# Part of the second stage run inside the last rounds of the first, with other load orders

## The diff under test

- A class Front holds stage B's buffers and steps for norm, transposition, convolution, projections and their copies, one function per engine and pair. Stage A calls them for pairs 0 and 1 inside its last rounds; stage B keeps pairs 2 and 3, interleaved with absolute(0), rotate_q(0) and choices(0).
- The moments are taken pair by pair, and GpSimd's power for them too. The preparation of the weights goes into stage A's first two rounds.
- SyncE loads x and the context of pair 0 first. The first matmuls and ScalarE wait for five transfers rather than seven and the context; ScalarE runs one small Exp early.
- SyncE moves the key parts back and issues the clearing writes at the end of stage A's block rather than in stage B's.
- The PSUM banks are allocated once for both stages; some buffers of stage A now lie in those of the routing.

```diff
+class Front:
+    def __init__(f, sb, sem, shared):
...
+    def moments_of_pair(f, nc, link, stats, g):
+        for b in (2 * g, 2 * g + 1):
+            last = nc.vector.bn_aggr(f.mv[:, b, :], stats[:, b, :])
+        link(last)
+        return nc.vector.tensor_scalar(f.vare[:, 2 * g:2 * g + 2], f.mv[:, 2 * g:2 * g + 2, 1], EPS, None, ALU.add)
...
+    def project(f, nc, qg, kv, wa, wb, l):
+        g, j = l // 2, l % 2
+        for c in range(2):
+            nc.tensor.matmul(qg[:, 0:400], f.xc[:, g % 2, c, j, :], wa[:, c, :], start=(c == 0), stop=(c == 1))
+        for c in range(2):
+            last = nc.tensor.matmul(kv[:, 0:384], f.xc[:, g % 2, c, j, :], wb[:, c, :], start=(c == 0), stop=(c == 1))
+        return last
+    def take_projections(f, nc, qg, kv, l):
+        nc.scalar.activation(f.Q[:, l, :], qg[:, 0:P], ACT.Silu)
+        nc.scalar.activation(f.G[:, l, :], qg[:, P:P + T], ACT.Silu)
+        nc.scalar.copy(f.D[:, l, :], qg[:, 384:400]).then_inc(f.s_qgd, 1)
+        nc.scalar.copy(f.KV[:, l, :], kv[:, 0:384]).then_inc(f.s_kv, 1)
...
 stage_a, sync
-            sp.dma_start(X[:, 0:2, :], x[0:2].rearrange("b p t -> p b t")).then_inc(sx, 16)
-            sp.dma_start(X[:, 2:NB, :], x[2:NB].rearrange("b p t -> p b t")).then_inc(sx, 16)
+            sp.dma_start(X[:, 0:2, :], x[0:2].rearrange("b p t -> p b t")).then_inc(sx[0], 16)
+            sp.dma_start(C[:, 0:2, :], ctx_in[0:2].rearrange("b p t -> p b t")).then_inc(sw, 16)
+            sp.dma_start(X[:, 2:NB, :], x[2:NB].rearrange("b p t -> p b t")).then_inc(sx[1], 16)
+            sp.dma_start(C[:, 2:NB, :], ctx_in[2:NB].rearrange("b p t -> p b t")).then_inc(sc_, 16)
...
+            sp.wait_ge(shared.s_kd, 16 * 8)
+            for j, part in enumerate(KPART):
+                sp.dma_start(shared.KS[16 * j:16 * (j + 1), :, :, :], shared.kd[:, part, :, :, :]).then_inc(shared.s_kin, 16)
...
+            for j, rows in [(j, shared.XG[i]) for i in range(2) for j in range(3)] + [(2, shared.YD[0]), (2, shared.YD[1])]:
+                sp.dma_start(rows[P * per * j:P * per * (j + 1), :].rearrange("(p t) d -> p t d", p=P), zeros...).then_inc(shared.s_zeroed, 16)
 stage_a, gpsimd
+            def rstd_of_pair(g):
+                pool.wait_ge(s_mv, 3 + g)
+                pool.tensor_tensor(front.rstd[:, 2 * g:2 * g + 2], front.vare[:, 2 * g:2 * g + 2], half[:, 0:2], ALU.pow).then_inc(s_rstd, 1)
...
                 pool.tensor_tensor(X[:, 2 * i:2 * i + 2, :], xa[:, :, :], C[:, 2 * i:2 * i + 2, :], ALU.add).then_inc(s_x1, 1)
+                if i >= 1:
+                    rstd_of_pair(i - 1)
+            rstd_of_pair(NP - 1)
 stage_a, scalar
-            act.wait_ge(sw, 7 * 16)
+            act.wait_ge(s_id, 3)
+            nc.scalar.activation(warm[:, :], half[:, 0:1], ACT.Exp)
+            act.wait_ge(sw, 5 * 16)
...
+            normed(0)
+            take_pT(NP - 1)
+            previous(0)
+            relu(NP - 2)
+            attended(NP - 1)
+            silu(0)
+            normed(1)
+            take_projections(0)
+            previous(1)
+            take_projections(1)
+            relu(NP - 1)
+            silu(1)
+            take_projections(2)
+            take_projections(3)
 stage_a, vector (weights(0) ahead of maxima(0); weights(1) and weights(2) after maxima(0) and maxima(1))
+                if i == 3:
+                    new_stats(0)
+                    moments_of_pair(0)
+            shift_of_pair(0)
+            layer_norm(NP - 2)
+            take_pT(NP - 1)
+            conv(0)
+            moments(NP - 1)
+            add_x(NP - 2)
+            new_stats(1)
+            moments_of_pair(1)
+            shift_of_pair(1)
+            layer_norm(NP - 1)
+            conv(1)
+            add_x(NP - 1)
+            new_stats(2)
+            moments_of_pair(2)
+            new_stats(3)
+            moments_of_pair(3)
 stage_a, tensor
+            mean_over_rows(NP - 2)
+            attend(NP - 1)
+            turn(0)
+            values(NP - 1)
+            project_out(NP - 2)
+            project(0)
+            mean_over_rows(NP - 1)
+            turn(1)
+            project(1)
+            project_out(NP - 1)
+            project(2)
+            project(3)
 stage_b, scalar
+            normed(2)
+            normed(3)
+            previous(2)
+            silu(2)
+            weight_of_choice(0)
+            previous(3)
+            silu(3)
+            for l in range(4, L):
+                take_projections(l)
 stage_b, vector
+            shift_of_pair(2)
+            shift_of_pair(3)
             absolute(0)
             rotate_q(0)
+            conv(2)
             choices(0)
+            conv(3)
 stage_b, tensor
+            turn(2)
+            project(4)
+            turn(3)
+            project(5)
+            project(6)
+            project(7)
```

More of the change, by code:

```diff
@@ L201, in ranks, with shift_of_pair, normed, turn @@
     last.then_inc(r.s_rank, 1)
+class Front:
+    def __init__(f, sb, sem, shared):
+        L, H, DV = NB, 16, 16
+        f.rwd = sb("b_rwd", [P, H, DV])
+        f.wtmp = sb("b_wtmp", [P, 2, T])
+        f.wmean = sb("b_wmean", [P, 2, H])
+        f.lp1 = sb("b_lp1", [P, L, H])
+        f.mv = sb("b_mv", [P, L, 2])
+        f.vare = sb("b_vare", [P, L])
+        f.rstd = sb("b_rstd", [P, L])
+        f.shift = sb("b_shift", [P, L])
+        f.xn = sb("b_xn", [P, 2, 2, T])
+        f.XP = sb("b_XP", [P, 2, L + 1, P])
+        f.y = sb("b_y", [P, 2, 2, P])
+        f.xc = sb("b_xc", [P, 2, 2, 2, P])
+        f.Q = sb("b_Q", [P, L, P])
+        f.G = shared.WD0
+        f.D = sb("b_D", [P, L, H])
+        f.KV = shared.SHW[:, :].rearrange("p (l n) -> p l n", l=L)
+        f.s_lp, f.s_wd, f.s_shift = sem("b_consts"), sem("b_weights_ready"), sem("b_shift")
+        f.s_xn, f.s_t, f.s_xt, f.s_y, f.s_xc, f.s_p = (sem("b_" + n) for n in ("xn", "transposed", "prev_sb", "conv", "xc", "proj"))
+        f.s_qgd, f.s_kv = sem("b_qgd_sb"), sem("b_kv_sb")
+    def moments_of_pair(f, nc, link, stats, g):
[3 more added lines that the diff above has]
+        return nc.vector.tensor_scalar(f.vare[:, 2 * g:2 * g + 2], f.mv[:, 2 * g:2 * g + 2, 1], EPS, None, ALU.add)
+    def shift_of_pair(f, nc, g):
+        ls = slice(2 * g, 2 * g + 2)
+        return nc.vector.scalar_tensor_tensor(f.shift[:, ls], f.mv[:, ls, 0], -1.0, f.rstd[:, ls], ALU.mult, ALU.mult)
+    def normed(f, nc, X, g):
+        for j in range(2):
+            l = 2 * g + j
+            last = nc.scalar.activation(f.xn[:, g % 2, j, :], X[:, l, :], ACT.Identity, bias=f.shift[:, l:l + 1], scale=f.rstd[:, l:l + 1])
+        return last
+    def turn(f, nc, banks, ident, g):
+        for c in range(2):
+            for j in range(2):
+                last = nc.tensor.transpose(banks[c][:, j * P:(j + 1) * P], f.xn[:, g % 2, j, c * P:(c + 1) * P], ident[:, :])
+        return last
+    def previous(f, nc, banks, cw, g):
+        for c in range(2):
+            last = nc.scalar.activation(f.XP[:, c, 1 + 2 * g:3 + 2 * g, :], banks[c][:, 0:256].rearrange("p (l b) -> p l b", l=2), ACT.Copy, scale=cw[:, c, 0:1])
+        return last
+    def conv(f, nc, banks, cw, g):
+        for c in range(2):
+            last = nc.vector.scalar_tensor_tensor(f.y[:, c, :, :], banks[c][:, 0:256].rearrange("p (l b) -> p l b", l=2), cw[:, c, 1:2],
+                                                  f.XP[:, c, 2 * g:2 * g + 2, :], ALU.mult, ALU.add)
+        return last
+    def project(f, nc, qg, kv, wa, wb, l):
+        g, j = l // 2, l % 2
+        for c in range(2):
+            nc.tensor.matmul(qg[:, 0:400], f.xc[:, g % 2, c, j, :], wa[:, c, :], start=(c == 0), stop=(c == 1))
+        for c in range(2):
+            last = nc.tensor.matmul(kv[:, 0:384], f.xc[:, g % 2, c, j, :], wb[:, c, :], start=(c == 0), stop=(c == 1))
+        return last
+    def take_projections(f, nc, qg, kv, l):
[3 more added lines that the diff above has]
+        nc.scalar.copy(f.KV[:, l, :], kv[:, 0:384]).then_inc(f.s_kv, 1)
@@ L235, in stage_a @@
         prec = sb("prec", [P, 2, 4])
-        pr = sb("pr", [P, 2, 4, T])
-        pn = sb("pn", [P, 4, T])
-        pT = sb("pT", [P, 4, T])
+        pr = route.XN[:, :, :].rearrange("p (a k) t -> p a k t", a=2)
+        pn, pT = (route.XT[:, c, :, :].rearrange("p (k u) n -> p k (u n)", u=2) for c in range(2))
         tx = sb("tx", [P, T])
+        warm = sb("warm", [P, 1])
         tstat = sb("tstat", [P, 6])
@@ L250, in stage_a @@
         ksp, kr = shared.ksp, sb("kr", [P, 2, T])
-        PS = [stack.enter_context(nc.psum_tensor(f"ps{i}", [P, 512], F32)) for i in range(8)]
-        sx, sc_, sw = sem("x_in"), sem("ctx_in"), sem("w_in")
+        PS = shared.PS
+        front = shared.front
+        shared.n_zero_dmas = 8
+        cw, wa, wb = shared.cw, shared.wa, shared.wb
+        sx, sc_ = [sem("x_in0"), sem("x_in1")], sem("ctx_in_late")
+        sw, sw2 = sem("w_in"), sem("w_in_late")
         s_id = sem("ident_ready")
@@ L333, in split @@
```

(186 more changed lines are left out.)

156 lines of the change are left out of this document (51 added, 105 removed).

## The computation

```python
x = x + _L0_xattn_ref(_layernorm(x), ctx, theta, phi, g, gamma, beta, out)   # stage A
x = x + _L0_ffn_ref(_layernorm(x), conv_w, Wq, Wk, Wv, Wg, router_w, Wout)   # stage B
x = x + _L1_xattn_ref(_layernorm(x), ctx, ctx, gamma)                        # stage C
x = x + _L1_ffn_ref(_layernorm(x), router, experts, shared experts)          # stage D

def _L0_xattn_ref(input1, input2, ...):          # input1: normed x, input2: ctx
    theta_x = einsum('ld,bdt->btl', theta_w, input2) + theta_b
    phi_x = einsum('ld,bdt->blt', phi_w, input1) + phi_b
    p = softmax(einsum('btl,bls->bts', theta_x, phi_x))
    g_x = einsum('ld,bdt->btl', g_w, input1) + g_b
    t_x = einsum('bts,bsl->blt', p, g_x)
    h = relu(norm over (l, t) of t_x * ln_gamma + ln_beta)
    return einsum('ol,blt->bot', out_w, h) + out_b + input2

def _L0_ffn_ref(x, ...):                         # the sequence is the 8 positions of dim 0
    x_prev = x shifted by one position
    x = silu(x_prev * conv_w[:, 0] + x * conv_w[:, 1])
    q, k, v, g = silu(x @ Wq), x @ Wk, x @ Wv, x @ Wg     # q and k are then rotated
    # the router picks one of two choices per head from v; position l attends to
    # earlier positions with the same choice; head norm, gate silu(g), then @ Wout
```

## Baseline

| what | before |
|---|---|
| time, median of 3 runs | 456.88 us |
| profiled execution | 452.61 us |
| span of the trace | 451.0 us |
| PE busy (share of span) | 306.3 us (68%) |
| DVE busy | 260.2 us (58%) |
| ACT busy | 131.4 us (29%) |
| POOL busy | 125.0 us (28%) |
| the first matmul begins | 15.31 us |
| last addition into X of stage A begins | 78.72 us |
| VectorE's absolute(0) of stage B begins | 106.06 us |

### One profiled run, no edit

One profiled execution on the slowest core, in us unless ns is written; L12 is line 12 of the kernel. 1 busy time (PEld: TensorE's weight loads), 2 busy tenths in 40 slices (PEclk: granted clock), 3 DMA queues, 4 the chain that ended last, 5 costly groups with the idle time before them and its releaser, 6 DMA issues. The chain is left out here.

```text
span 451.0 us, 6346 instructions
## 1 busy us (share of the span) xinstructions
PE 306.3 (68%) x2204; PEld 198.7 (44%) x2204; DVE 260.2 (58%) x579; ACT 131.4 (29%) x269; POOL 125.0 (28%) x169
## 2 busy tenths in 40 slices
PE   0665654199628760262589979698498998959882
PEld 0343332155316650110345546346376776746352
DVE  3265544516999957862368886568426643447144
ACT  0153310556320110010356656220026443414110
POOL 1724223403300006000001020047770003730472
PEclk9987856589788986555589999889879999998997
DMA  8201700898999900699143400295699994994333
GB/s 260 90 0 14 136 1 0 105 128 170 384 353 339 300 0 2 125 162 121 15 144 143 144 4 3 78 416 218 211 413 349 363 307 139 318 356 152 129 103 98
DMA packets 59717, 76.62 MB, mean 170 GB/s; under 512 B 5227, under 2 KB 55147, under 8 KB 57859
## 3 DMA queue, kind: packets, MB, share of 16 engines
q1 hardware_dynamic: 43171, 53.27, 40.1%
q10 hardware_dynamic: 13120, 13.47, 12.1%
q0 software_dynamic: 3392, 9.44, 6.3%
HBM read 41.37 MB, written 34.70 MB: 169 GB/s over the span
## 5 line engine op out<-in xcount | busy, mean ns | idle before, releaser
L1206 DVE TENSOR_REDUCE c_nm<-pm 128x2 f32<-128x512 f32 x64 | 41.0, 684 | 29.2 <-PE pm L1274 28.6
L1171 ACT ACTIVATE c_pT<-c_pe 128x1024 f32<-128x1024 f32 x32 | 32.7, 1024 | 40.1 <-PE c_pe L1293 40.1
L1524 POOL DMA_INDIRECT expert_rows_in<-XN,d_slots x32 | 31.9, 996 | 15.8 <-issue 15.8
L1293 PE MATMUL c_pe<-c_QS,KS 99*128 99x256 bf16 x128 | 20.9, 289 | 16.0 <-DMA c_QS<-max_parts 16.0
L962 PE MATMUL b_po<-WGU,ident 128*128 128x256 f32 x72 | 21.5, 452 | 14.0 <-DVE WGU L885 12.6
L1274 PE MATMUL pm<-KS,c_QS 96*128 96x256 bf16 x128 | 26.8, 322 | 5.9 <-DMA c_QS<-q_parts 3.2
L1812 PE MATMUL pm<-ident,d_xg 128*128 128x128 f32 x144 | 22.0, 302 | 10.5 <-DMA d_xg<-expert_rows_in 10.5
L962 PEld LDWEIGHTS b_po<-WGU,ident 128*128 128x128 f32 x72 | 15.7, 228 | 19.7 <-DVE WGU L885 15.5
L1701 DVE TENSOR_TENSOR d_sgs<-d_pgu,d_sgs 128x256 f32<-128x256 f32 x18 | 7.6, 425 | 28.1 <-ACT d_sgs L1579 28.0
L1820 PE MATMUL d_pgu<-d_WGU,d_xgT 128*64 128x128 f32 x384 | 23.6, 276 | 0.2 <-issue 0.2
L1132 POOL TENSOR_TENSOR c_nmr<-c_nmT,c_nms 16x128 f32<-16x128 f32 x8 | 3.3, 417 | 73.2 <-ACT c_nmT L1161 73.2
(11 more groups left out here) (283 smaller groups left out, 671.6 us busy)
## 6 DMA issues: line engine op xcount, KB each, us to landing
expert_rows_in<-b_zeros SPq DMA_DIRECT2D x6, 2048.0 KB, 16.7
d_xg<-expert_rows_in SPq DMA_DIRECT2D x18, 512.0 KB, 6.9
expert_rows_out<-d_hs ACTq DMA_DIRECT2D x16, 512.0 KB, 5.4
d_WGU<-w_gu_dram SPq DMA_DIRECT2D x3, 2048.0 KB, 10.9
expert_rows_out<-b_zeros SPq DMA_DIRECT2D x2, 2048.0 KB, 17.4
KS<-k_parts SPq DMA_DIRECT2D x6, 512.0 KB
d_WD<-w_down_turned_dram SPq DMA_DIRECT2D x3, 1024.0 KB, 13.3
c_QS<-q_parts ACTq DMA_DIRECT2D x6, 384.0 KB, 13.2
```

The source lines that it names most:

```text
L1171: nc.scalar.activation(pT[:, b % 2, u // 2, 4 * (u % 2):4 * (u % 2) + 4, :], PE2[u % 2][:, :].rearrange("p (h q) -> p h q", h=4), ACT.Exp, ...
L1206: nc.vector.tensor_reduce(nm[:, b % 2, h, :], PM[h % 2][:, :].rearrange("p (c l) -> p c l", c=NC), X_AXIS, ALU.max, negate=True).then_inc( ...
L1293: last = nc.tensor.matmul(PE2[u % 2][:, k * T:(k + 1) * T], KS[0:ROWS + 3, b, h0 + k, c * P:(c + 1) * P], QS[0:ROWS + 3, b, h0 + k, :], st ...
L1524: pool.indirect_dma_start(out=XG[hh][:, :], out_offset=bass.IndirectOffsetOnAxis(ap=slots[:, hh, i:i + 1], axis=0), in_=XN[:, HB * hh + i ...
```

## Measured

New time over old: 1.0364, so slower.

| what | before | after |
|---|---|---|
| time, median | 456.62 us (4 runs) | 473.25 us (4 runs, 470.95 to 476.13) |
| ratio after to before, 95% interval | | 1.0364 (1.0298 to 1.043) |
| profiled execution, span | 452.61, 451.0 us | 470.95, 469.3 us |
| last addition into X of stage A begins | 78.72 us | 81.34 us |
| VectorE's absolute(0) begins | 106.06 us | 124.22 us |

A forecast was written before the change was run, and what follows sets the result against it. Engine-to-engine chains set the pace until the first choice weights can be formed, then VectorE. 22 us sooner at absolute(0) leaves 20: 456.9 - 20 = 437, plus 1.5 for small misses: 438.5 us, range 432 to 446.

The forecast's parts named there:

- The first use of the projections 22 us sooner, at 84: Second stage's start: VectorE begins absolute(0) near 89, less 5 from the start, so 84 us instead of 106.
- the four projections fit into the last rounds: First stage's end: room for two pairs' norm, convolution and projections; projections and last pair's shift 3.5 us behind the last addition.
- The clearing writes are under way sooner, so the gain stays: After the second stage: later work is kept and writes start sooner, so the 20 us gain stays to the end.
- The way to the other side: Interleaved queues stretch the last rounds by 15 us, clearing writes hold up later loads by 8: 460 us; slower given 0.04.
- 5 us for the start: Kernel start: fewer transfers awaited and the table loaded ahead; first matmul on normed rows near 11.5 us, 5 us gained.
- The last addition 5.5 us later in the round: First stage's end: in-order queues with the added steps put the last addition some 5.5 us later in the round.
- VectorE's wait for GpSimd's power of pair 0: First stage's last rounds: VectorE waits for this power before its layer norm, 2.5 us.
- About 5 us of TensorE for a pair of positions: Projections: two matmul groups, four matmuls of 400 columns, take 3.0 us before, so each pair costs TensorE about 5.
- 1.8 us for the last pairs' convolutions: Second stage after absolute(0): the last pairs' convolutions, 1.8 us, now stand inside VectorE's work, busy 42.1 of 44 us.
- the forecast 20 us: End of the second stage: 20 us left of the 22 us gained at absolute(0).

## Review

### Why the prediction was wrong

**The main cause: a block's end waits for SyncE, and the clearing writes hold SyncE.** The prediction let stage B begin as soon as its data were there. But the stages are blocks, and each block's end is a meeting of all five engines. The change put SyncE's eight clearing writes of 2 MB into stage A's block. SyncE was held in issuing them from 59.96 to 122.42 us, while the other engines were through with the block at 86.8 us, and all were released at 123.0. In the kernel before the same issues took about as long (86.88 to 147.2 us) and cost nothing, because stage B's own work lasted until 170.5. With the writes alone put back into stage B's block the changed kernel took 440.9 us instead of 473.3, 2.6% less than the kernel before, which took 453.8 beside it; with SyncE's copies and writes alone moved in the kernel before, it took 500.8, 10.3% more; with half of the writes moved the changed kernel took 453.0, no difference from the kernel before that can be measured.

**The first use of the projections 22 us sooner, at 84: wrong, it came 18 us later, at 124.2.** 34.1 of the 40.2 us between forecast and measurement are that wait: without it VectorE's absolute(0) begins at 90.1, 16 us sooner than before. The other 6.1 are two terms: with the writes put back the last addition ends at 84.5 instead of the 80.5 forecast (some 2 of these 4 us are that execution's own: its first maxima came at 18.80, the changed kernel's at 16.74, with the same start code), and absolute(0) follows 5.6 behind it instead of 3.5. That the four projections fit into the last rounds was right: they were copied by 86.8 us in the changed kernel.

**"The clearing writes are under way sooner, so the gain stays": this had the sign wrong.** I looked for what transfers do to other transfers. The way to the other side that I named (460 us) had the writes too, but as a hold-up of later loads. No load had to be held up; the issuing engine was, and with it everybody.

**5 us for the start: right at the first pair, gone by the third; the preparation moved into the first rounds, put at nothing, cost about as much.** The first matmul on normed rows did begin 5.3 us sooner (10.88 against 16.22) and the first pair's maxima 5.0 sooner (16.74 against 21.71), but the second pair's only 1.4 (26.27 against 27.64) and the third pair's 0.5 later (37.38 against 36.89). VectorE's copies now ran beside GpSimd's context split and memsets. The timeline of the changed kernel, GpSimd and VectorE:

```profile
20.31 3.42 DVE L583 TENSOR_SCALAR XT<-XN,prec 128x256 f32<-128x256 f32 x4
20.39 1.29 POOL L419 TENSOR_TENSOR kr<-C,ksp 128x512 f32<-128x512 f32 x1
...
23.65 2.36 DVE L562 TENSOR_SCALAR xn<-X,mv,rstd 128x256 f32<-128x256 f32 x2
...
23.92 1.94 POOL L433 MEMSET b_one<- 3x2048 bf16 x1
```

The four normalizations of the probabilities took 3.42 us against 1.49 before, the two of the rows 2.36 against 0.72: 3.6 us. In the kernel before with only SyncE's part and two memsets moved, the same four normalizations took 3.22 us, beside a memset of 1.83, and the second pair's maxima came 1.8 us later than before (29.41 against 27.64), with a start that was not changed. The Trainium skill, "SBUF — State Buffer", section "Who interferes with whom", says that such single-input VectorE operations can take a port pair that they share with GpSimd, and that whichever starts first has it for its whole instruction. These rows agree: the slowest of the four took 1.31 us beside a GpSimd instruction of 1.29, the slower of the two 1.97 beside the memset of 1.94, against 0.34 with nothing beside. With the writes put back, taking the early start away as well changed 440.9 to 442.5 us, and the runs of the two overlap.

**The last addition 5.5 us later in the round, less 5 for the start: it came 2.6 us later on the clock instead of 0.5, and the 5.5 was nearly met by luck.** The interleaved queues were to cost it. The additions of GpSimd into X tell where the time went; the first of them in the kernel before, then the first and the last with the writes put back and the start as before:

```profile
46.34 1.27 POOL L347 TENSOR_TENSOR X<-xa,C 128x512 f32<-128x512 f32 x1 [4.06 <-DVE xa L477]
```

```profile
50.96 1.28 POOL L438 TENSOR_TENSOR X<-xa,C 128x512 f32<-128x512 f32 x1 [3.75 <-DVE xa L606]
...
84.70 1.30 POOL L438 TENSOR_TENSOR X<-xa,C 128x512 f32<-128x512 f32 x1 [4.02 <-DVE xa L606]
```

With the old start the last addition comes 6.0 us later than before (84.70 against 78.72), but 4.6 of them had arisen by the first addition, ahead of any step of stage B's norm, convolution or projections. From the first addition to the last it is 33.7 us against 32.4 before, and 34.5 in the changed kernel: the interleaved rounds cost 1.4 to 2.1 us, not 5.5. With only SyncE's part and two memsets moved, in the kernel before, the last addition came 3.8 us later (82.54), 3.4 of it by the first one (49.70), which lies ahead of SyncE's moved issues (59.1 us on). So the memsets' new place, which the prediction put at nothing, makes most of the 4.6. VectorE's wait for GpSimd's power of pair 0, priced at 2.5 us, was 0.8.

**About 5 us of TensorE for a pair of positions: near, though from a misread row.** The 3.04 us for four matmul records of 400 columns were taken for a pair's; they are one position's, at a granted clock of 0.50 (the level of 1.2 GHz, 90 to 94 us in the kernel before). The next position's four took 1.51 us. In the changed kernel the last two positions' projections ran from 80.3 to 85.7 us, 5.4 us, at a granted clock of 1.00.

**1.8 us for the last pairs' convolutions inside stage B's work: 3.5 in all.** VectorE also stood 3.2 us before the second of them, for ScalarE's scaled copy, which waits for its transposition behind a projection in TensorE's queue. Stage B from absolute(0) on took 69.3 us in the changed kernel and with the writes put back alike, against 65.8.

With the wait gone, what is left of the forecast 20 us is 16.0 at absolute(0), less 3.5 in the rest of stage B, less 0.3 in stage C, and 1.5 gained behind it: 13.7 us, the difference of the spans (451.0 and 437.3). Without SyncE's wait the kernel took 440.9 us, near the forecast of 438.5, but in part by luck: the kernel before took 453.8 beside it and not 456.9, and the gain was 12.9 us, not 18.4.

### What to carry to other kernels

Before work is moved over the end of a block, look when each engine gets there, SyncE too: an engine without arithmetic can be the last one, and its issues are not free when its queue still has transfers to move. The page's busy shares and its chain of what ended last show none of it in the kernel before; the drains at the block's end and the length of SyncE's issue lines do (in the kernel before those ended 24 us before the next meeting, unnoticed). A gain at the start of a chain is worth what is left of it two rounds later, and preparation that is moved into a busy round has a price, a memset on another engine too (3.4 us by the first addition here).

### What the runs showed of the hardware

An issue can take long, and how long goes with what stands before it on the queue. In the changed kernel the first clearing write was issued in 0.67 us and the second in 27.4, right behind the copies of the key parts; the windows of that kernel (stretch, us, busy by engine, clock, DMA share, GB/s):

```profile
60.00:88.00 28.00, 19.25 (x68) 11.62 (x68) 13.87 (x50) 11.77 (x31) 10.64 (x13) 0.84 0.98 140
88.00:123.00 35.00, 0.00 (x0) 0.00 (x0) 0.00 (x0) 0.00 (x0) 0.00 (x0) 0.52 1.05 356
```

Until 88 us the DMA engines move 140 GB/s, behind it 356. In the kernel with the writes back, where the last key part was issued 27 us ahead of the first write, no issue took more than 7.6 us and all eight took 39.7 instead of 62.4. I read this as SyncE waiting until the slow key copies had left its queue; that was not isolated in a run.

TensorE's matmuls could take nearly twice as long at the same granted clock. The eight that sum the first pair's values took 1.08 us in the kernel before, after a pause of 2.0 us, at a granted clock of 1.00 (31 to 33 us), the level of 2.4 GHz. With the writes put back they took 1.97 after 4.3 us, and with the old start as well 1.97 after 2.6, both with the granted clock at 1.00 (from 20 to 44 us). In the changed kernel it was 1.98 us after 4.3, at a mean of 0.50 (28 to 34 us), the level of 1.2 GHz. The pause alone does not tell the slow from the fast: with the writes put back the eight transpositions ahead of the pause were slow too, 1.94 us at 1.00, against 1.10 in the kernel before with SyncE's part moved. What separates them is not shown.
